# Eight-core group norm and 7x7 depthwise convolution: the scale chain moved one channel later, into another PSUM bank

### What does this kernel compute?

```python
# x: (32, 384, 56, 56) float32; _gn: 32 groups of 12 channels, each image normalised by itself
def _gn(v, G=32, eps=1e-5):
    g = v.reshape(B_, G, C_ // G, H_, W_)
    m = jnp.mean(g, axis=(2, 3, 4), keepdims=True)
    s = jnp.var(g, axis=(2, 3, 4), keepdims=True)
    return ((g - m) / jnp.sqrt(s + eps)).reshape(v.shape)

z = _gn(x)
bias = (b77 + b53 + b35)[None, :, None, None]
out = x + dwconv(z, w77, 3, 3) + dwconv(z, w53, 2, 1) + dwconv(z, w35, 1, 2) \
        + dwconv(dwconv(z, w7w, 0, 3), w7h, 3, 0) + dwconv(dwconv(z, w5w, 0, 2), w5h, 2, 0) + bias
```

### Which lines change?

The summing matmul moves from step 8 to step 9 of a group and writes, for the second to fourth group, to the unused end of the third bank of transpose slot 0 and no longer to the first half's bank in `cps`; the convolution no longer waits for the mean. VectorE issues the whole chain at the end of step 8, after the low part of channel 10, and then normalises the next group's channel 0 itself, the strips that ScalarE did. On TensorE the transposes of the next group's channel 0 come after the convolution of channel 10, which was behind them. ScalarE's `high` is issued two channels ahead and not three from step 10 to step 5 of the next group. GpSimd fills channel 0's outside rows first. The statistics are dealt out anew, and channels 17, 18, 29 and 30 leave TAKEN, so that VectorE adds their first half.

```diff
     N_EARLY = [9, 8, 0, 0]
-    STAT_COUNTS = [[0, 3, 4, 3, 3, 4, 5, 1, 1, 2, 2, 3],
-                   [2, 2, 2, 2, 2, 1, 1, 1, 1, 2, 2, 2],
-                   [2, 2, 2, 2, 2, 2, 1, 0, 0, 0, 0, 0],
+    STAT_COUNTS = [[0, 3, 4, 3, 3, 3, 3, 3, 0, 3, 3, 3],
+                   [2, 1, 2, 1, 2, 1, 2, 1, 0, 2, 3, 3],
+                   [2, 2, 2, 2, 2, 1, 1, 1, 0, 0, 0, 0],
                    [0] * CG]
-    TAKEN = (3, 4, 5, 6, 17, 18, 29, 30)
+    TAKEN = (3, 4, 5, 6)
     CONV_FIRST = 4
     STATS_AHEAD_OF_LOW = {1: 2, 2: 1}
-    REST_STEPS = {3: (0, 2), 8: (1, 0), 11: (1, 1)}
-
-
-    TRIPLE_AT, SCALE_AT = 6, 8
-
-    PAD_STEPS = {9: [(1, 0)], 10: [(1, 1)]}
+    REST_STEPS = {3: (0, 2), 9: (1, 0), 11: (1, 1)}
+
+
+    TRIPLE_AT, SCALE_AT, CATCH_UP = 7, 9, 5
+
+    PAD_STEPS = {10: [(1, 0), (1, 1)]}
     PAD_STEPS_LAST = {1: (2, 0), 2: (2, 1)}
...
         tps = ctx.enter_context(nc.psum_tensor("tps", [P, 2, 3 * BANK], fp32))
         cps = ctx.enter_context(nc.psum_tensor("cps", [P, 2, BANK], fp32))
-        qps = cps[:, 0, BANK - NCH * 3 * Q:BANK]
+        quads = [cps[:, 0, BANK - NCH * 3 * Q:BANK]] + [tps[:, 0, 3 * BANK - NCH * 3 * Q:3 * BANK]] * (GROUPS - 1)
         weights_loaded = sem("weights_loaded")
         strip_zeroed = sem("strip_zeroed")
...
         lows_zeroed = sem("lows_zeroed")
         z_ready = sem("z_ready")
         z_last_ready = sem("z_last_ready")
+        z_opening_ready = sem("z_opening_ready")
         pads_second = sem("pads_second")
         pads_rest = sem("pads_rest")
         values_ready = sem("values_ready")
...
             d, k = REST_STEPS[i]
             return (g + d, k) if g + d < GROUPS else None
+        def catching_up(g, i):
+
+            return (i > SCALE_AT and not last_group(g)) or (g > 0 and i <= CATCH_UP)
+
         def later(g, i, d):
             g2, i2 = g + (i + d) // CG, (i + d) % CG
...
             elif g == 0:
                 eng.wait_ge(pad_ready, 2 * (i // TRIO - 1))
             else:
-                eng.wait_ge(pad_ready, (g * NCH + i // CHUNK) * 2)
+                eng.wait_ge(pad_ready, 4 + (g - 1) * (2 * NCH + 2) + 2 * (i // CHUNK + (2 if i else 1)))
         def halo_bank(j, side, i0=0, i1=TRIO):
...
                     if i == SCALE_AT and not last_group(g):
                         pad_values(g + 1)
                         pool.wait_ge(values_ready, g + 2)
-                        for side in range(2):
-                            pads(g + 1, 0, side)
+                        for i0, i1 in ((0, 1), (1, CHUNK)):
+                            for side in range(2):
+                                pad_rows(g + 1, i0, i1, side).then_inc(pad_ready, 1)
                         pool.wait_ge(norm_ready, g + 2)
                         rest_high(*due)
+                        normalise_last(g + 1, 0)
+                        rest_low(*due)
                     g2, i2, there = later(g, i, 4)
-                    if there:
+                    if there and i2:
                         normalise_last(g2, i2)
-                    if due and i == SCALE_AT:
-                        rest_low(*due)
-                    elif due:
+                    if due and i != SCALE_AT:
                         rest_high(*due)
                     if 0 < n < LAST:
                         if n in TAKEN:
...
             def normalise(g, i):
                 n = g * CG + i
-                if g > 0 and i == 0:
+                if g > 0 and i == 1:
                     act.wait_ge(norm_ready, g + 1)
                 wait_pads(act, g, i)
                 if n in (2, 3):
...
                         take_second_half(g, i + 1)
                     elif CONV_FIRST <= g * CG + i < LAST:
                         take_second_half(g, i)
+                    due = (0, 1) if g * CG + i == 0 else rest_due(g, i)
+                    if due and i == SCALE_AT:
+                        rest_copy(*due)
+                    g2, i2, there = later(g, i, 2)
+                    if there and catching_up(g, i):
+                        high(g2, i2)
                     g2, i2, there = later(g, i, 4)
-                    if there:
+                    if there and i2:
                         normalise(g2, i2)
                     if g * CG + i in TAKEN:
                         take_first_half(g * CG + i)
-                    due = (0, 1) if g * CG + i == 0 else rest_due(g, i)
-                    if due and (i == SCALE_AT or i == 0):
+                    if due and i == 0:
                         rest_copy(*due)
                     g2, i2, there = later(g, i, 3)
-                    if there:
+                    if there and i2 and (not catching_up(g, i) or i == CATCH_UP):
                         high(g2, i2)
                     if due and not (i == SCALE_AT or i == 0):
                         rest_copy(*due)
...
                 dve.wait_ge(quad_ready, g + 1)
                 nc.vector.memset(pace[:, :], 0.0)
-                nc.vector.bn_aggr(mv[:, :], qps).then_inc(mean_ready, 1)
+                nc.vector.bn_aggr(mv[:, :], quads[g]).then_inc(mean_ready, 1)
                 dve.wait_ge(mean_ready, g + 1)
                 nc.vector.tensor_scalar(var_eps, mv[:, 1:2], EPS, None, ALU.add).then_inc(var_ready, 1)
...
                 dve.wait_ge(newton_step, 2 * g + 2)
                 nc.vector.tensor_scalar(norm[:, g % XRING, 0:1], r0, newton, None, ALU.mult)
                 nc.vector.tensor_scalar(norm[:, g % XRING, 1:2], rough_shift, newton, None, ALU.mult).then_inc(norm_ready, 1)
+
+            def normalise_opening(g):
+
+                dve.wait_ge(norm_ready, g + 1)
+                wait_pads(dve, g, 0)
+                dve.wait_ge(transposed, g * CG - 1)
+                nc.vector.tensor_scalar(z_tiles(g * CG, 0, NT_ACT), x_tiles(g % XRING, 0, 0, NT_ACT),
+                                        norm[:, g % XRING, 0:1], norm[:, g % XRING, 1:2], ALU.mult, ALU.add).then_inc(z_opening_ready, 1)
             def low(g, i):
...
                 count = (NCH - 1) * PER + CHUNK * PER_FIRST if g == 0 else NSTAT
                 pieces = [(g + 1, p) for p in range(behind, count)] + [(g + 2, p) for p in range(N_EARLY[g])]
                 for i in range(CG):
-                    if i == SCALE_AT and not last_group(g):
+                    if i == SCALE_AT - 1 and not last_group(g):
+                        low(g, i + 2)
+                        add_first_half(g, i)
+                        variance(g + 1)
                         scale_and_shift(g + 1)
+                        normalise_opening(g + 1)
+                        continue
                     if g * CG + i not in TAKEN:
                         add_first_half(g, i)
                     at = sum(STAT_COUNTS[g][:i])
-                    sooner = STAT_COUNTS[g][i] if i == SCALE_AT - 1 else STATS_AHEAD_OF_LOW.get(g * CG + i, 0)
+                    sooner = STATS_AHEAD_OF_LOW.get(g * CG + i, 0)
                     for of, p in pieces[at:at + sooner]:
                         statistics(of, p)
-                    if i == SCALE_AT - 1 and not last_group(g):
-                        variance(g + 1)
                     g2, i2, there = later(g, i, 2)
                     if there:
                         low(g2, i2)
...
                 n = g * CG + i
                 if t == 0:
-                    pe.wait_ge(z_ready, n + 1)
+                    if g > 0 and i == 0:
+                        pe.wait_ge(z_opening_ready, g)
+                    else:
+                        pe.wait_ge(z_ready, n + 1 - g)
                     wait(pe, lo_ready, n - 1)
                 if t == NT_ACT:
                     pe.wait_ge(z_last_ready, n + 1)
...
                 for h in (1, 0):
                     if h == 0:
                         wait_first_half_free(pe, n)
-                        if i == SCALE_AT and not last_group(g):
-                            pe.wait_ge(mean_ready, g + 2)
                     elif n == 1:
                         pe.wait_ge(half_added, 1)
                     else:
...
                     pe.wait_ge(rest_hi_ready, 1)
                     add_rest(i, rest, True).then_inc(half_done[1], 1)
-            def share_triples(g, start):
+            def share_triples(g):
                 pe.wait_ge(spread_ready, g + 1)
-                nc.tensor.matmul(qps, same[:, :], spread[:, :, :].rearrange("p q v -> p (q v)"),
-                                 start=start, stop=True, skip_group_check=True).then_inc(quad_ready, 1)
+                nc.tensor.matmul(quads[g], same[:, :], spread[:, :, :].rearrange("p q v -> p (q v)"),
+                                 start=True, stop=True, skip_group_check=True).then_inc(quad_ready, 1)
             pe.wait_ge(ident_ready, 1)
             pe.wait_ge(copy_ready, 1)
...
             stay_awake(N_AWAKE[0])
             pe.wait_ge(halos_taken, 2)
             shift_halos(3)
-            share_triples(0, True)
+            share_triples(0)
             stay_awake(N_AWAKE[1])
```

(6 more changed lines are left out.)

### What did one profiled run look like?

How to read it: one execution, slowest core, us unless ns; L and a number is a source line. 1 busy time by engine, 2 the same in 40 slices (tenths; PEclk the granted TensorE clock), 3 DMA queues, 4 the chain that set the end, 5 groups by cost and what they waited for, 6 DMA issues and landing times.

```text
span 184.1 us, 5094 instructions; the slowest of 8 cores (179.5 to 184.1 us)
## 1 busy us (share of the span) xinstructions
PE 163.1 (89%) x1930; PEld 154.3 (84%) x1930; DVE 148.5 (81%) x264; ACT 147.4 (80%) x190; POOL 152.3 (83%) x210
## 2 busy tenths in 40 slices
PE   0095989998997999999968999999999999999991
PEld 0042679898996999999957999999999999999990
DVE  5787877899999999999829599999885657575752
ACT  6830379999996899989955889899969999999630
POOL 7897958786999999998858998988999999875440
PEclk9999999999999999999997999999999999999999
DMA  4999999999999999999999769999999338080485
GB/s 121 237 296 335 301 301 313 288 273 304 333 299 283 299 296 210 338 236 281 235 281 391 198 191 255 406 358 252 291 357 284 80 98 322 7 345 7 177 319 208
DMA packets 17668, 47.90 MB, mean 260 GB/s; under 512 B 2570, under 2 KB 4791, under 8 KB 17644
## 3 DMA queue, kind: packets, MB, share of 16 engines
q1 hardware_dynamic: 14961, 43.12, 73.1%
q0 software_dynamic: 1152, 2.77, 8.1%
q10 hardware_dynamic: 1531, 1.68, 3.4%
HBM read 28.05 MB, written 19.51 MB: 258 GB/s over the span
## 4 chain that ended last, share of the span: by engine, by line
PE 40%; DMA 28%; SPq 20%; DVE 3%; issue 3%; ACT 2%; ACTq 2%; DVEq 0%
PE cps L1135 18%; DMA xin<-in_x_dram 16%; PE tps L1095 12%; SPq L434 10%; PE cps L1145 9%; DMA out_dram<-xin 8%; SPq L448 5%; DMA bias_strip<-bstrip 3%; SPq L439 2%; SPq L418 2%; DVE xL L969 1%; ACT rstrip L811 1%; SPq L410 1%; ACTq L706 1%; PE cps L1112 1%
## 5 line engine op out<-in xcount | busy, mean ns | idle before, releaser
L1135 PE MATMUL cps<-band,xT 122*128 122x168 f16 (+1 forms) x864 | 77.0, 234 | 2.9 <-DVE mv L949 2.2
L1135 PEld LDWEIGHTS cps<-band,xT 122*128 122x128 f16 x864 | 63.1, 98 | 4.6 <-issue 3.3
L969 DVE TENSOR_TENSOR xL<-tps,xT 120x1152 f16<-120x1152 f32 x47 | 63.3, 1348 | 1.1 <-ACT xT L759 1.0
L759 ACT ACTIVATE xT<-tps 120x1280 f16<-120x1280 f32 x47 | 58.3, 1241 | 7.1 <-PE tps L1092 6.8
L672 POOL TENSOR_TENSOR xin<-xin,y 128x490 f32<-128x490 f32 x46 | 52.3, 1137 | 9.8 <-DVE xin L977 9.0
L1095 PE MATMUL tps<-ident,z 128*120 128x128 f32 x432 | 55.9, 276 | 1.2 <-ACT z L751 0.7
L751 ACT ACTIVATE z<-xin,norm 128x720 f32<-128x720 f32 x48 | 47.9, 998 | 4.0 <-DVE norm L963 2.9
L1095 PEld LDWEIGHTS tps<-ident,z 128*120 128x120 f32 x432 | 47.4, 138 | 2.0 <-issue 1.8
L1145 PE MATMUL cps<-band,xL 122*128 122x168 f16 (+1 forms) x432 | 46.0, 232 | 0.3 <-DVE xL L969 0.3
L977 DVE SCALAR_TENSOR_TENSOR xin<-cps,chan,xin 128x378 f32<-128x378 f32 (+1 forms) x42 | 25.6, 609 | 20.7 <-PE cps L1145 19.2
L905 DVE BATCH_NORM_STATS2 bns<-xin 128x6 f32<-128x448 f32 x56 | 32.4, 611 | 2.9 <-DMA xin<-in_x_dram 2.9
(11 more groups left out here) (94 smaller groups left out, 107.7 us busy)
## 6 DMA issues: line engine op xcount, KB each, us to landing
out_dram<-xin SPq DMA_DIRECT2D x47, 392.0 KB, 10.2
xin<-in_x_dram SPq DMA_DIRECT2D x16, 560.0 KB, 10.3
xin<-in_x_dram SPq DMA_DIRECT2D x16, 476.0 KB, 11.7
xin<-in_x_dram SPq DMA_DIRECT2D x16, 392.0 KB, 10.6
band<-taps_strip POOLq DMA_DIRECT2D x22, 112.5 KB, 6.9
rband<-rest_strip ACTq DMA_DIRECT2D x9, 105.0 KB
xin<-in_x_dram SPq DMA_DIRECT2D x6, 84.0 KB, 12.7
out_dram<-xin ACTq DMA_DIRECT2D x1, 392.0 KB, 2.8
```

The source lines that it names most:

```text
L759: nc.scalar.activation(xT[0:KP, i % 3, :], tps[0:KP, i % 2, 0:(NT + 1) * P], ACT.Copy).then_inc(hi_ready, 1)
L969: nc.vector.tensor_tensor(xL[0:KP, i % 3, :], tps[0:KP, i % 2, 0:NT * P], xT[0:KP, i % 3, 0:NT * P], ALU.subtract).then_inc(lo_ready, 1)
L1135: nc.tensor.matmul(dst[:, :, col:col + cols], xT[0:KB, i % 3, t * P:(t + 1) * P], mats[part][:, :, off:off + cols], start=(t, part) == (sp ...
```

### What were the times without the change?

| what | value |
|---|---|
| time, median of 3 runs | 185.73 us |
| the profiled execution: its time; span of its slowest core (3) | 185.96 us; 184.1 us |
| spans of cores 0 to 7, us | 182.2, 179.5, 180.0, 184.1, 182.2, 180.2, 182.8, 180.1 |
| mean granted clock of cores 0 to 7 | 0.998, 0.994, 1.000, 0.990, 1.000, 1.000, 1.000, 1.000 |
| core 3 busy: TensorE matmuls, weight loads | 163.1 us (89%), 154.3 us (84%) |
| VectorE, ScalarE, GpSimd | 148.5 (81%), 147.4 (80%), 152.3 us (83%) |
| TensorE's convolution (L1135) idle, of that until VectorE's mean (L949) | 2.9 us, 2.2 us |

### Did it help?

The kernel now needs 6.0% more time.

The changed kernel takes 195.8 us (median of four runs, 195.65 to 195.89) where the kernel before takes 185.1 us on the same chip (184.21 to 186.63): ratio 1.060, 95% interval [1.054, 1.065]. All cores are slower alike, with spans of 192.7 to 194.0 us where they had 179.5 to 184.1.

A forecast was written before the change was run, and what follows sets the result against it. TensorE was taken to bound the kernel where the change acts. 185.7 - 1.5 (first group's step) - 2.0 (slowest core's second-group stall) + 0.4 (new VectorE waits) = 182.6 us, range 180.5 to 185.9.

The forecast's parts named there:

- TensorE bounds the kernel where the change acts: Between transposes of neighbouring channels, TensorE sets the pace, 2.99 us when nothing is missing; it loses its beat around the scale chain.
- The first group's step wins back about 1.5 us: First group's step with the summing matmul, 4.93 us: every core wins about 1.5 of the 1.9 us extra.
- The statistics no longer hold VectorE for their data: Second group, slowest core: statistics issued about 6 us later, so VectorE's 2.85 us wait for data goes.
- The 2 us it was to bring: Slowest core gains up to 4.8 us, but cores at 182.2 to 182.8 us then become slowest, so 2 counted.
- Convolving channel 10 first gives the chain about another 1.8 us of TensorE work to hide behind: TensorE at the scale chain: channel 10's convolution put first covers about another 1.8 us of the chain.
- 0.4 us were given back for new waits on VectorE: Allowance in the sum for new waits on VectorE, where little room is left: 0.4 us slower.
- The cost that it did estimate there: Three normalisations added to VectorE, estimated at 0.8 to 1 us each.
- The way to the other side that was named: VectorE, waiting for sum and root, then normalising, delays low parts 1.5 us in three groups: 188 us; slower by over 1%: 0.11.

### Why was the prediction wrong?

Forecast was 182.6 us (180.5 to 185.9), faster by over 1% at 0.70. Measured is 195.8 us against 185.1, slower by 6.0% [5.4, 6.5].

The main cause: the scale chain got less time and more work. Between the matmul that sums the statistics and the transposes of the next group's channel 0, TensorE had two convolutions and one channel's transposes to do, 5.3 us by the trace of before, the sum included; after the change it has two convolutions, about 4.1 us with the sum at its usual pace. The chain through GpSimd (outside rows, rest strips, the copy by ScalarE, the low part) took 5.4 us before, inside the 6.3 us it had until its result was wanted; it takes 7.7 us after, with 5.1 to be had, so about 2.6 us are missing (third group, slowest core of either kernel). On core 3, whose clock stayed at 0.996, the two steps at the boundary of each group lose 4.6, 3.7 and 3.7 us against the usual pace, and the three behind them 0.8 to 1.8 more: 15.7 us in all, where the kernel before lost 3.4 around its chain on a core whose data had come in time (core 1). With the chain put back a step and the next channel 0 transposed ahead of channel 10's convolution, the statistics dealt out to suit and the rest of the change kept, the kernel took 189.5 us: of the 10.7 us lost, this schedule holds 6.3 (by the ratio to the kernel before on the same chip, 1.022, it is 3.8 of the 6.0 per cent). With the schedule kept and GpSimd's part shortened (the band load behind it, the outside rows in two instructions and not four) and channel 9's addition ahead of VectorE's normalisation, it took 192.5 us, 3.3 of the 10.7 (1.038, so 2.2 of the 6.0 per cent).

Point by point:

- TensorE bounds the kernel where the change acts, with 2.99 us from channel to channel: right; its idle time at the chain is what the change lengthened.
- The first group's step wins back about 1.5 us, since the sum goes to a bank that no addition reads: the step did fall from 4.93 to 2.99 us, but one channel later TensorE waits 1.26 us in front of the summing matmul, now for VectorE's low part of channel 10, which reads the new bank. The wait for a reader of the bank moved and did not go, and the first group loses the most at its boundary.
- The statistics no longer hold VectorE for their data: right. The 2.85 us wait that one core had is nowhere in the trace after. The 2 us it was to bring can't be read from a total that loses so much more, and it was not run alone.
- "Convolving channel 10 first gives the chain about another 1.8 us of TensorE work to hide behind": this step failed. It counted the convolution put in front and not the step that the later start takes away, a convolution and channel 11's transposes. A step is 2.99 us and a convolution 1.95, so the cover shrinks; the net is 5.3 us down to 4.1. With the chain in step 9, channel 10 first does help, 195.8 against 204.3 us without it; with the chain in step 8 it costs, 196.8 against 189.5 us (ratios 1.070 and 1.022), because TensorE then wants the bank of channel 9's second half, which ScalarE takes late, behind a copy that waits for GpSimd (2.2 us of waiting in the second group, 5.1 in all three).
- 0.4 us were given back for new waits on VectorE. Nothing in the sum priced GpSimd's queue, though three numbers of the trace of before did: the band load of 1.16 us, which moving the chain from step 8 to 9 puts ahead of it, the outside rows (1.8 us), and the rest strips (0.63 and 0.49 us).
- The cost that it did estimate there, 0.8 to 1 us for VectorE's normalisation, was close: 1.04.
- The way to the other side that was named, VectorE blocked in front of its normalisation, gave 188 us by 1.5 us a group. VectorE is blocked, 2.1 us a group, but by GpSimd and not by the sum or ScalarE's root, and TensorE does wait as long for the addition behind it. But that wait isn't what binds: with the addition moved ahead of that wait the kernel took 196.0 us, no less than the change.
- The clock is a small part. It fell after the stalls: on core 6 the nine transposes after the first stall take 2.13 us and not 1.15. But core 3, at a mean granted clock of 0.996, has a span of 192.7 us beside core 6's 194.0 at 0.980. The Trainium skill, in "TensorE: Matmul & The Clock Gate", section "Part 1: The HAM clock gate", gives the gate two states, 1.2 and 2.4 GHz; the trace agrees, with 2.13 for 1.15 us, a factor of 1.85 and so close to two.

The Trainium skill says in "PSUM — Partial Sum Buffer", section "Engine vs sequencer instructions", that the queues of ScalarE, VectorE and GpSimd are strict FIFO. The runs agree: with the chain in step 8 and channel 10 convolved first, channel 9's second half, whose last matmuls had run by about 102.5 us, was taken by ScalarE at 104.97, core 4, behind a rest copy that waited 3.2 us for GpSimd and a high part of 1.2 us.

Open: the 4 us by which the kernel with the old schedule and the rest of the change still exceeds the kernel before (1.022). VectorE's normalisation, the split rows, the highs two channels ahead, the shorter TAKEN and the low part now ahead of the sum were not separated. The last is the one that its trace points to: TensorE waits 3.1 us in all for that low part, 2.1 of it in the first group, where the matmuls behind the wait run slowly (eight take 1.27 us and not 0.72) and the step takes 7.1 us where the kernel before took 5.0. That this is most of the 4 us was not tested.

### What carries over to other kernels?

When a chain is moved, price it on every engine it crosses, from its first input to the moment its last product is wanted, and count as cover only the work that stays between the two: moving the start by a step takes that step's cover away. Then look at what stands in each in-order queue just before the new place; a DMA issue of 1.1 us that came behind the chain in one step lay in front of it in the next. Where several waits end close together, the first of them tells little: one taken away in front of a later bound (here the addition) buys nothing.

### What did the hardware show that was not expected?

Splitting GpSimd's filling of the outside rows, the same elements in four instructions and not two, raised it from 1.8 to 2.7 us. On core 6, third group, the two short ones (168 elements per partition) took 0.48 us each, the first long one (504) 0.76, and the last, which ran beside VectorE's normalisation, 1.03, where one of 672 takes 0.90. By the three undisturbed times an instruction costs about 0.33 us and 0.85 ns per element, an estimate from these rows, so the two instructions more cost about 0.65 us; the other 0.27 us are put down to the overlap with VectorE, which every chain of the change has. The last one:

```profile
148.47 1.03 POOL L587 TENSOR_SCALAR xin<-xin,inside,norm 128x504 f32<-128x504 f32 x1
```

VectorE's normalisation of 720 elements took 1.04 us where it began while GpSimd was filling rows, and 0.66 us in the run with GpSimd's chain shortened, where it began first; there GpSimd's rest strips (line 614) took 1.00 us and not the usual 0.63. These are the two rows of that run, core 1:

```profile
104.53 0.66 DVE L983 TENSOR_SCALAR z<-xin,norm 128x720 f32<-128x720 f32 x1 [0.82 <-POOL xin L587]
104.61 1.00 POOL L614 TENSOR_SCALAR zf<-xin,norm 128x160 f32<-128x160 f32 x1 [0.17 <-POOL xin L587]
```

In both cases the one that came second lost about 0.38 us. The Trainium skill, in "SBUF — State Buffer", section "Who interferes with whom", describes this as an exclusive lock on a port pair that the two engines share, held for a whole instruction. The rows agree in that the second one pays. They do not show that it loses the whole overlap: the records overlap by 0.58 us here and by 0.64 in the changed kernel, and 0.38 was lost (spans on GpSimd are rough).
